# Routed expert work in steps of four tiles instead of two

## The edit

A step takes four tiles (`WIDE = 4`): 80 routed and 8 shared steps. The ring of rows has four steps of four tiles, the ring of results three steps of four tiles. The second tile of each pair has its down weights loaded, two such loads a step. TensorE loads the places of a step's weights one step ahead. The turned inner rows go into the gate bank of the same step, and the freed banks widen the bank of turned rows. Two steps' worth of `find_weights` is done in one step, on half as much room for `metas`.

```diff
+WIDE = 4
-SHARED_STEPS = N // (2 * P)
-SPARSE_STEPS = (N * TOP_K // P + EXPERTS) // 2
+SHARED_STEPS = N // (WIDE * P)
+SPARSE_STEPS = (N * TOP_K // P + EXPERTS) // WIDE
...
-SHARED_FIRST = 2
+SHARED_FIRST = 1
...
-        x_in = [sb(f"x_rows{n}", [P, 2, XW]) for n in range(8)]
+        x_in = [sb(f"x_rows{n}", [P, WIDE, XW]) for n in range(4)]
...
-        y = [sb(f"y{n}", [P, 2, D]) for n in range(4)]
+        y = [sb(f"y{n}", [P, WIDE, D]) for n in range(3)]
...
-        bank_x, bank_g, bank_i, bank_y = bank("bank_x", 2), bank("bank_g", 2), bank("bank_i", 2), bank("bank_y", 2)
+        bank_x, bank_g, bank_y = bank("bank_x", 4), bank("bank_g", 2), bank("bank_y", 2)
...
             def free_rows(s):
-                if s >= 8:
-                    sp.wait_ge(sig["x_turned"], s - 7)
+                if s >= 4:
+                    sp.wait_ge(sig["x_turned"], s - 3)
                     if sparse(s):
-                        sp.wait_ge(sig["y_ready"], s - 7)
-                    if sparse(s - 8):
-                        sp.wait_ge(sig["row_named"], number(s - 8) + 1)
+                        sp.wait_ge(sig["y_ready"], s - 3)
+                    if sparse(s - 4):
+                        sp.wait_ge(sig["row_named"], number(s - 4) + 1)
                     else:
-                        sp.wait_ge(sig["y_copied"], s - 7)
+                        sp.wait_ge(sig["y_copied"], s - 3)
...
             def load_sparse(s):
                 free_rows(s)
...
-                for j in range(2):
+                for j in range(WIDE):
                     at = sp.snap(regs[2 * j], min_val=1, max_val=SLOT_ROWS - P)
-                    sp.dma_start(x_in[s % 8][:, j, :], slot_d[bass.ds(at, P), :]).then_inc(done, 16)
-                at = sp.snap(regs[3], min_val=0, max_val=(GROUPS * P - INNER) * GROUP + GROUP - 1)
-                sp.dma_start(dp[INNER:P, s % 8 * D:(s % 8 + 1) * D], down_rows[bass.ds(at, INNER, GROUP), :])\
-                  .then_inc(done, 16)
+                    sp.dma_start(x_in[s % 4][:, j, :], slot_d[bass.ds(at, P), :]).then_inc(done, 16)
+                for h in range(2):
+                    at = sp.snap(regs[4 * h + 3], min_val=0, max_val=(GROUPS * P - INNER) * GROUP + GROUP - 1)
+                    place = s % 4 * 2 + h
+                    sp.dma_start(dp[INNER:P, place * D:(place + 1) * D], down_rows[bass.ds(at, INNER, GROUP), :])\
+                      .then_inc(done, 16)
...
-            for s in range(8):
+            for s in range(4):
                 load(s)
             for s in range(STEPS):
...
-                if s + 8 < STEPS:
-                    load(s + 8)
+                if s + 4 < STEPS:
+                    load(s + 4)
...
             def turn_inner(s):
                 pe.wait_ge(sig["gated"], s + 1)
-                if s >= 2:
-                    pe.wait_ge(sig["inner_copied"], s - 1)
-                nc.tensor.transpose(bank_i[:, s % 2, 0:P], inter[s % 2][:, :, :].rearrange("p j x -> p (j x)"),
-                                    identity[:, :]).then_inc(sig["inner_turned"], 1)
+                for h in range(2):
+                    mm = nc.tensor.transpose(bank_g[:, s % 2, h * P:(h + 1) * P],
+                                             inter[s % 2][:, 2 * h:2 * h + 2, :].rearrange("p j x -> p (j x)"),
+                                             identity[:, :])
+                mm.then_inc(sig["inner_turned"], 1)
...
             for s in range(STEPS + 3):
...
+                if s < STEPS and sparse(s):
+                    load_places(s)
                 if 0 <= s - 2 < STEPS:
                     turn_inner(s - 2)
```

More of the change, by code:

```diff
@@ L77, in decoder @@
         rows = place.enter_context(nc.sbuf_tensor("rows", [1, 2 * TILE_ROWS], I32))
-        slot_of = place.enter_context(nc.sbuf_tensor("slot_of", [P, 3, 2 * SPARSE_STEPS], F32))
+        slot_of = place.enter_context(nc.sbuf_tensor("slot_of", [P, 3, WIDE * SPARSE_STEPS], F32))
     attention = {name: nc.alloc_semaphore(name) for name in ATTENTION_SIGNALS}
@@ L439, in pass_tables @@
                 sp.dma_start(places[:, :], place_d.rearrange("(o a) b -> o (a b)", o=1)).then_inc(weights["tables_in"], 16)
-                sp.dma_start(slot_of[:, :, :], bound_d[:, 0:2 * SPARSE_STEPS].partition_broadcast(P))\
+                sp.dma_start(slot_of[:, :, :], bound_d[:, 0:WIDE * SPARSE_STEPS].partition_broadcast(P))\
                   .then_inc(weights["tables_in"], 16)
@@ L1349 @@
 slots_numbered slots_open
-x_in0 x_in1 x_in2 x_in3 x_in4 x_in5 x_in6 x_in7
+x_in0 x_in1 x_in2 x_in3
 x_turned x_copied gate_up_done silu_done gated inner_turned inner_copied y_ready y_copied
 row_matched row_named row_bounded
-y_stored0 y_stored1 y_stored2 y_stored3 y_scattered0 y_scattered1 y_scattered2 y_scattered3
+y_stored0 y_stored1 y_stored2 y_scattered0 y_scattered1 y_scattered2
 slots_as_float w_matched w_kept w_summed
@@ L1372, in expert_phase @@
         sb("home_rest", [P, GU_W + DP_W - (LOADS * COLS + 3 * BY_PE + 8) * D])
-        sb("tables_home", [P, 4 * TILE_ROWS + 6 * SPARSE_STEPS])
+        sb("tables_home", [P, 4 * TILE_ROWS + 3 * WIDE * SPARSE_STEPS])
         stat = sb("stat", [P, 2, 6])
@@ L1379, in expert_phase @@
         identity = sb("identity3", [P, P])
-        x_in = [sb(f"x_rows{n}", [P, 2, XW]) for n in range(8)]
[L1381 to L1384, removed]
-        y = [sb(f"y{n}", [P, 2, D]) for n in range(4)]
-        beyond = sb("outside", [P, 2 * SPARSE_STEPS], U32)
+        x_in = [sb(f"x_rows{n}", [P, WIDE, XW]) for n in range(4)]
+        xt = [sb(f"x_turned{n}", [P, WIDE, C, P]) for n in range(2)]
+        silu = [sb(f"silu{n}", [P, WIDE, INNER]) for n in range(2)]
+        inter = [sb(f"inter{n}", [P, WIDE, INNER]) for n in range(2)]
+        inter_t = [sb(f"inter_t{n}", [P, 2, P]) for n in range(2)]
+        y = [sb(f"y{n}", [P, WIDE, D]) for n in range(3)]
+        beyond = sb("outside", [P, WIDE * SPARSE_STEPS], U32)
         part = sb("part", [P, 1])
         column = sb("column", [P, TOP_K])
[L1390 to L1393, removed]
+        match = [sb(f"match{n}", [P, WIDE, TOP_K]) for n in range(2)]
+        matched = [sb(f"matched{n}", [P, WIDE]) for n in range(2)]
+        named = [sb(f"named{n}", [P, WIDE], U32) for n in range(2)]
+        target = [sb(f"target{n}", [P, WIDE], U32) for n in range(4)]
         slots = sb("slots", [P, TILES, TOP_K], U32)
         slots_f = sb("slots_f", [P, TILES, TOP_K])
-        metas = sb("metas", [P, TILES, 2 * EXPERTS])
+        metas = sb("metas", [P, TILES // 2, 2 * EXPERTS])
         w_match = sb("w_match", [P, TOP_K, EXPERTS])
@@ L1411, in expert_phase @@
                 order.append(("shared", SHARED_FIRST + n // 11))
-        META_STEPS, META_TILES = (4, 16, 40, 68), TILES // 4
+        META_STEPS, META_TILES = (2, 6, 28, 40), TILES // 4
         steps_of = {step: s for s, step in enumerate(order)}
@@ L1421, in y_free @@
         def y_free(s):
-            uses = sum(order[k][0] == order[s][0] for k in range(s % 4, s + 1, 4))
+            uses = sum(order[k][0] == order[s][0] for k in range(s % 3, s + 1, 3))
             if sparse(s):
-                return sig[f"y_scattered{s % 4}"], 32 * uses
-            return sig[f"y_stored{s % 4}"], 16 * uses
+                return sig[f"y_scattered{s % 3}"], 16 * WIDE * uses
+            return sig[f"y_stored{s % 3}"], 16 * uses
         def rows_loaded(s):
-            return sig[f"x_in{s % 8}"], sum(48 if sparse(k) else 16 for k in range(s % 8, s + 1, 8))
+            return sig[f"x_in{s % 4}"], sum(16 * (WIDE + 2) if sparse(k) else 16 for k in range(s % 4, s + 1, 4))
         block = stack.enter_context(nc.Block())
@@ L1456, in load_shared @@
                 free_rows(s)
[L1457 to L1461, removed]
+                sp.dma_start(x_in[s % 4][:, :, :],
+                             row_d[WIDE * P * k:WIDE * P * (k + 1), :].rearrange("(j p) d -> p j d", p=P))\
+                  .then_inc(sig[f"x_in{s % 4}"], 16)
+            regs = [sp.alloc_register(f"row_reg{n}") for n in range(2 * WIDE)]
             down_rows = down.rearrange("g p (a n) -> (g p a) n", a=GROUP)
@@ L1465, in load_sparse @@
                 free_rows(s)
-                i = 2 * 2 * number(s)
-                sp.reg_load(regs, rows[0:1, i:i + 4])
-                done = sig[f"x_in{s % 8}"]
-                for j in range(2):
+                i = 2 * WIDE * number(s)
+                sp.reg_load(regs, rows[0:1, i:i + 2 * WIDE])
+                done = sig[f"x_in{s % 4}"]
+                for j in range(WIDE):
                     at = sp.snap(regs[2 * j], min_val=1, max_val=SLOT_ROWS - P)
-                    sp.dma_start(x_in[s % 8][:, j, :], slot_d[bass.ds(at, P), :]).then_inc(done, 16)
-                at = sp.snap(regs[3], min_val=0, max_val=(GROUPS * P - INNER) * GROUP + GROUP - 1)
-                sp.dma_start(dp[INNER:P, s % 8 * D:(s % 8 + 1) * D], down_rows[bass.ds(at, INNER, GROUP), :])\
-                  .then_inc(done, 16)
```

(105 more changed lines are left out.)

6 lines of the change are left out of this document (3 added, 3 removed).

## The program it belongs to

```python
logits = x @ gate_w.T
topv, topi = jax.lax.top_k(logits, TOP_K)            # 8 of 64 experts for each of 4096 tokens
rw = jax.nn.softmax(topv, axis=-1)
W = jnp.zeros((N, E)).at[jnp.arange(N)[:, None], topi].set(rw)
gu = jnp.einsum('nh,eih->nei', x, gu_w)              # 256 -> 2 x 64 for each expert
gate, up = (gu[..., :I], gu[..., I:])
inter_w = jax.nn.silu(gate) * up * W[:, :, None]
out = jnp.einsum('nei,ehi->nh', inter_w, dp_w)       # 64 -> 256
sh_inter = jax.nn.silu(x @ sh_gate_w.T) * (x @ sh_up_w.T)
out = out + jax.nn.sigmoid(x @ sh_gate1_w.T) * (sh_inter @ sh_down_w.T)
```

## Baseline

| | us |
|---|---|
| median of 3 runs | 1920.69 (1917.76 to 1927.14) |
| the profiled execution | 1928.98 |
| its span in the trace | 1927.2 |
| PE (TensorE) busy | 1572.8 (82%) |
| DVE (VectorE) busy | 1266.5 (66%) |
| POOL (GpSimd) busy | 1048.7 (54%) |
| ACT (ScalarE) busy | 688.5 (36%) |
| DVE copy of y, line 1759, 160 times | 110.1 busy, 121.8 idle before, mostly until something outside the engines' records ("remote") ended |
| POOL scatter, line 1536, 320 times | 317.4 busy, 304.2 idle before |

### Profiler output for the unedited kernel

The page is one execution under the profiler, slowest core; times in us unless marked ns, Lnnn a source line. Parts: engine busy times, 40 slices in busy tenths (PEclk is TensorE's granted clock), DMA queues, the critical chain, the costliest instruction groups (busy, mean ns, idle before and its releaser), DMA issues. The chain is left out here.

```text
span 1927.2 us, 34749 instructions
## 1 busy us (share of the span) xinstructions
PE 1572.8 (82%) x9744; PEld 1282.2 (67%) x9744; DVE 1266.5 (66%) x3827; ACT 688.5 (36%) x1526; POOL 1048.7 (54%) x1023
## 2 busy tenths in 40 slices
PE   4799989899899798989989873787777887777585
PEld 3687877778788687777878763565555665555453
DVE  3688878778777887788887844345555555433386
ACT  3344434343343333434344321222222222222253
POOL 3457656666566666666565642555555555555321
PEclk7799999999999999999999966988888889898799
DMA  6322221222213111121111295655555555554497
GB/s 239 127 83 96 77 98 61 88 84 83 92 61 106 49 58 65 44 74 46 62 61 42 72 263 165 200 179 171 166 175 163 165 160 166 160 172 132 178 422 286
DMA packets 182291, 250.08 MB, mean 130 GB/s; under 512 B 30796, under 2 KB 158873, under 8 KB 177700
## 3 DMA queue, kind: packets, MB, share of 16 engines
q1 hardware_dynamic: 148500, 173.38, 28.6%
q0 software_dynamic: 27648, 69.28, 9.8%
q10 hardware_dynamic: 6032, 6.13, 0.9%
HBM read 138.03 MB, written 119.02 MB: 133 GB/s over the span
## 5 line engine op out<-in xcount | busy, mean ns | idle before, releaser
L1536 POOL DMA_INDIRECT expert_out_scratch<-y,target x320 | 317.4, 992 | 304.2 <-DVE y L1759 207.2
L556 POOL DMA_INDIRECT slot_scratch<-xrow x256 | 258.3, 1009 | 187.7 <-DVE xrow L1172 116.2
L596 PE MATMUL bank_c<-wq_w,x1t 128*128 128x512 f32 x768 | 230.3, 458 | 73.6 <-DVE q_work L1014 68.2
L596 PEld LDWEIGHTS bank_c<-wq_w,x1t 128*128 128x128 f32 x768 | 167.8, 226 | 125.3 <-DVE q_work L1014 81.3
L1595 PE MATMUL bank_g<-gu,x_turned 128*128 (+1 forms) x1408 | 221.1, 307 | 7.9 <-issue 6.4
L501 POOL TENSOR_TENSOR q_rs<-q_ve,minus_half 128x8 f32<-128x8 f32 x64 | 137.4, 2147 | 159.7 <-DVE q_ve L1003 156.2
L1614 PE MATMUL bank_y<-dp,inter_t 64*128 (+1 forms) x352 | 138.2, 476 | 95.8 <-DVE y L1759 75.7
L1595 PEld LDWEIGHTS bank_g<-gu,x_turned 128*128 128x128 f32 x1408 | 199.6, 218 | 21.3 <-issue 20.6
L1651 ACT ACTIVATE x_turned<-bank_x 128x512 f32<-128x512 f32 x176 | 105.2, 598 | 278.7 <-PE bank_x L1577 155.4
L742 PE MATMUL bank_d<-wo_w,o2t 128*128 128x256 f32 x1536 | 196.4, 289 | 2.0 <-DVE o2t L931 2.0
L742 PEld LDWEIGHTS bank_d<-wo_w,o2t 128*128 128x128 f32 x1536 | 190.7, 196 | 2.7 <-DVE o2t L931 2.7
(11 more groups left out here) (237 smaller groups left out, 3304.6 us busy)
## 6 DMA issues: line engine op xcount, KB each, us to landing
x_rows<-slot_scratch SPq DMA_DIRECT2D x320, 136.0 KB
results<-expert_out_scratch SPq DMA_DIRECT2D x32, 1152.0 KB, 10.3
slot_scratch<-zeros SPq DMA_DIRECT2D x16, 816.0 KB, 4.2
dp<-in_down SPq DMA_DIRECT2D x161, 64.0 KB
slot_scratch<-zeros SPq DMA_DIRECT2D x8, 1088.0 KB, 9.4
gu<-in_gate_up SPq DMA_DIRECT2D x11, 768.0 KB
expert_out_scratch<-y,target POOLq DMA_INDIRECT x320
token_row_scratch<-xrow SPq DMA_DIRECT2D x32, 136.0 KB
```

What stands on the lines that cost most here:

```text
L556: nc.gpsimd.indirect_dma_start(out=slot_d[:, :], out_offset=bass.IndirectOffsetOnAxis(ap=xrow[slot][:, SLOT8 + k:SLOT8 + k + 1].bitcast(U3 ...
L596: last = nc.tensor.matmul(target, left[a][:, c, :], right(b, c), start=(n == 0 and c == 0), stop=(n == len(PASSES) - 1 and c == C - 1))
L1536: nc.gpsimd.indirect_dma_start(out=y_d[:, :], out_offset=bass.IndirectOffsetOnAxis(ap=target[n % 8][:, j:j + 1], axis=0), in_=y[s % 4][:, ...
```

## Expected

TensorE paces the routed stage without being full; the changed kernel's loads lose their lead. 76 steps of 5.0 + 5.5 us and 12 without the wait add 246 us, the clock 76, to 1920.7: about 2240 us, 8 in 10 between 2110 and 2390.

## Timing with the edit

Slower: a run takes 22.2% more time than it did.

The changed kernel takes 2350.74 us (median of 9 runs, 2344.28 to 2358.38), the kernel before 1923.39 us (10 runs): a ratio of 1.2221, 95% interval 1.2198 to 1.2244.

The account below looks back on a forecast made before the run.

Parts of the forecast that it names:

- the lost prefetch distance: Routed stage: load of step s+4 waits for projection of step s, so the whole load lies on almost every step's path.
- the load of one routed step: Routed steps: six issues, 2.3 us, then 672 KB landing, 3.2 us; 5.5 us in all, at 76 steps.
- The rest of the step: Routed stage, apart from the load: 5.0 us for a four-tile step, plus 1 us for TensorE running slower after idle time.
- a lower clock: TensorE after idle time: eight matmuls took 1.85 us instead of 1.15; 1 us a step added, 76 us.
- The 12 steps without a wait: Steps of the changed kernel whose load does not hold up TensorE: 12, at 5.0 us each.
- The 3.48 us a step before: Kernel before, routed stage: average time between transpose starts of two-tile steps, (1748.9 - 1219.9) / 152.
- If nothing else changed, a four-tile step would cost about 5.0 us: Routed stage: halving the number of steps pays each fixed wait half as often, 5.0 us instead of 6.96.
- its copy of y waits for a scatter to land: Kernel before, routed stage: about 1 us of a step is waiting, mostly for VectorE's copy of y, held by a scatter.
- The strongest way to the other side: Routed loads land under 1.5 us after the projection, so halved waits outweigh them: about 1870 us; chance of faster 0.04.

## Afterwards

### Why the prediction was right, and where it was off

**The main cause is the lost prefetch distance, as predicted.** The ring of down weights reaches four steps back instead of eight, while the projection that empties a place still runs three steps behind the transposes. A load may start only when the projection four steps back is done, and that is TensorE's last work before it needs the load. In the changed kernel TensorE waited 478.4 us for down weights, in 76 waits. With that ring alone made eight steps deep the ratio to the kernel before fell from 1.222 to 1.029, and the wait to 64.0 us; with five steps the ratio was 1.045. Conversely, the kernel before with its rings cut to four steps and two-tile steps kept took 2717 us instead of 1892. So neither the width of the step nor the size of its bursts was needed for the loss.

**The load was under-sized.** The prediction gave the load of one routed step (six issues, then the landing) 5.5 us; the wait for it was 478.4 / 76 = 6.3 us. In the step of the changed kernel that its timeline shows it was 6.84 us: 0.81 us until the first issue (not in the forecast), 3.61 us until the end of the sixth (2.3 us was forecast; there is time between issues too) and 2.42 us to land and be noticed (3.2 us was forecast). The pieces erred in both directions.

**The rest of the step was nearly right.** 5.0 us of work and 1.0 us for a lower clock were forecast. Measured: (1028 - 478.4) / 87 = 6.3 us. The granted clock fell from 0.89 to 0.71 over the steps, and eight transposes took 1.97 us behind a wait against 1.09 us at the full clock. TensorE's busy time over all steps was 477 us before, 5.4 us for each of 88 four-tile steps and not 5.0, and 540 us after, so the lower clock cost 63 us where 76 were forecast. The 12 steps without a wait were forecast at 5.0 us, without the clock's share. The three differences, 76 x 0.8 + 76 x 0.3 + 12 x 1.3, make 99 of the 111 us by which 2351 us exceeds the forecast 2240 us. (The 3.48 us a step before came from dividing by 152 steps where 151 intervals lie between the starts; 3.50 us changes the sum by 4 us.)

**"If nothing else changed, a four-tile step would cost about 5.0 us" was not borne out.** With the ring of down weights made eight steps deep the steps took 651 us by that run's profile, or 7.4 us a step of four tiles, more than the 6.96 us of two steps of two. Giving the scatter targets their eight steps back as well (ratio 1.030) and splitting each load on top of that (1.029) changed nothing. Part of it is a reach that is still short: with the weights' ring at eight, TensorE still waits 64.0 us for down weights, almost all of it for loads behind the shared steps, and that is about as much as the 53 us by which that run is slower than the kernel before. Such a load overwrites rows that the shared step's copy of y still reads, since the ring of rows has four steps. Storing the shared step's result three steps later (1.033) left this wait where it was, and no run deepened the ring of rows. Taken off, these 64.0 us would leave 6.7 us a step ((651 - 64.0) / 88, an estimate), far from 5.0 us still.

**What VectorE waited for was misread.** The prediction said that its copy of y waits for a scatter to land. Waits in the kernel before:

```profile
PE bank_y L1614 <- DVE y L1759: 75.7, 47, 2.8
...
DVE y L1759 <- remote: 87.7, 43, 3.3
...
ACT x_turned L1651 <- remote: 68.5, 27, 3.9
```

In its trace, the signal that ended the 43 waits of VectorE is the one that TensorE's projection raises, and no scatter's. ScalarE's copy of the turned rows, which waits for TensorE alone, stood 68.5 us in the same way. So it is TensorE's own signals that come late, and a deeper ring of results would not be expected to remove that. It did not matter for the outcome, since the lost reach overran it. It did matter for the gain: 1 us of waiting a step was booked as a fixed cost that wider steps would halve.

**The strongest way to the other side**, by the prediction, was loads that land within 1.5 us of the projection, so that halved waits would make the kernel faster. It failed on the issuing alone: in the step that the timeline of the changed kernel shows, the sixth issue ended 4.4 us after the projection.

### What to carry to other kernels

Count a ring's reach in steps, not in bytes: the distance at which a load runs ahead is the ring's steps minus the passes for which a step holds its place, and a wider step with the same room takes it away. Here a place is held for four passes, from the transposes to the projection at the end of the third pass after them. So a ring of four left nothing, a ring of five one pass, which gave back most of the loss, and a ring of eight four. Only the small ring with the late reader had to grow for that, not the large one of rows; that the short ring of rows costs nothing behind the shared steps was not shown. When wider steps are meant to halve a wait, first find out what ends that wait: one that the profile gives to no engine may not come once per step at all (43 times at 160 copies here).

### What the hardware showed unexpectedly

By these traces, in which the ends of matmuls are modelled, signals of TensorE can arrive microseconds after the work that raises them. In the changed kernel, where SyncE issues its loads while TensorE is idle, no copy of turned rows by ScalarE started more than 0.04 us after the work that it waits for had ended and ScalarE was free, and no issue of row loads took over 0.46 us. In the kernel with two-tile steps and four-step rings none was late either. In the kernel before, 47 of 176 such copies started over 1 us late, up to 4.1 us, and single issues took up to 1.17 us. With the ring of down weights at eight steps it was 27 of 88, up to 8.0 us. ScalarE's "remote" waits there, before its copies and its silu, came to 124.7 + 98.2 us (44 waits, up to 9.6 us), against 68.5 + 21.2 us in the kernel before (35 waits, up to 4.0 us).

The late signals coincide with stretches in which SyncE's issues are slow, as when four took 3.71 us; in that stretch TensorE's own transposes started 1.4 us apart too. That one holds up the other was not shown: splitting the loads left both the waits and the time as they were. Nor are the steps the only place: in the attention phase of the changed kernel VectorE has 44.3 us of "remote" waits (19, up to 3.3 us) before one of its additions, at a signal of TensorE. The cause stays open.
